# Last stage of a conditioned transformer block: o turned by DMA transposes instead of by TensorE

## The chip, the cores and the metric

The kernel runs on one core of a Trainium2 chip. The time is device microseconds of one execution of the whole program; of several runs the median counts. TensorE is called PE here, VectorE DVE, ScalarE ACT, GpSimd POOL, and SyncE, which issues the DMAs, SP.

## The reference

Two sequences of 1024 tokens with 288 features are rotated by a matrix that depends on a condition, and then go through one transformer block whose shifts, scales and gates come from the same condition. The part that matters here is the block's second half, after attention has given o, cut to its core:

```python
o = o.transpose(0, 2, 1, 3).reshape(B, N, H) @ w_proj + b_proj
x = x + g_msa[:, None, :] * o
xn2 = _ln(x) * (1 + sc_mlp[:, None, :]) + sh_mlp[:, None, :]
h = jax.nn.gelu(xn2 @ w1 + b1, approximate=True)
x = x + g_mlp[:, None, :] * (h @ w2 + b2)
```

H is 288 and the hidden width 1152. All data are fp32. A product of fp32 operands is computed from fp16 halves: each operand is split into a high half (its cast to fp16) and a low half (the rest, cast to fp16), and high x high, high x low and low x high are added up in PSUM.

## The kernel before

There are 16 tiles of 128 tokens. After attention the kernel holds o for all of them in SBUF, in rows (a token to a partition), in `o_tok`. The last stage goes over 8 chunks of two tiles each (n0 and n0+1, called j = 0 and 1), and every engine runs its own `chunk_c` for them, written out by hand by `pairs_of`. Semaphores tie the engines together; each engine takes its instructions in the order in which they are written.

In one chunk PE makes nine blocks of 128 hidden units (`c_up`, lines 1403 and 1404, seven matmuls each), ACT puts each through gelu (line 945) and casts it to its high half (line 948), DVE makes the low half (`split_hid`, line 1885), and PE multiplies with w2 (`c_down`, line 1414, 27 matmuls for each of the two tiles). DVE adds the residual (`c_result`, lines 1894 and 1899) and SP stores the tile.

Between these pieces lies the front half for the two tiles of the next chunk, n0+2 and n0+3. POOL copies a row tile of o to `o_row`, with its last 32 features three times (lines 685 and 686; one chunk earlier still). PE turns it in three 128-column pieces into PSUM bank 0 (`c_turn_o`, lines 1267 and 1268), after the hidden blocks 0 and 2. ACT copies it to SBUF (line 927, two instructions), POOL makes the halves in fp16 (`c_low`: two casts in line 701, two subtractions in lines 703 and 705), and PE multiplies with w_proj after the hidden blocks 5 and 7 (`c_project`, lines 1274 and 1275). DVE then gates (line 1854), adds the residual (1859) and takes the moments (1861, 1866), POOL takes the reciprocal deviation (710, 712), DVE normalises both tiles (1799, 1800), PE turns them in the midst of `c_down` (`c_turn_x`, again lines 1267 and 1268), ACT modulates (936), and DVE splits (`split_x`, lines 1877 to 1881). The next chunk's first `c_up` waits for that split. So the places of the hidden splits and of the front half on DVE stand in one order:

```python
for m in range(FF):
    split_hid(c_no, m)
    if b_next is not None and m == 5:
        c_residual(n0 + 2, 0, b_next, c_no + 1)
    if b_next is not None and m == 7:
        c_residual(n0 + 3, 1, b_next, c_no + 1)
```

The first two tiles go another way (`first_pieces`, beside the end of attention), which the change leaves as it is. Chunk 7 has no next chunk, so 14 tiles go through the steps above, in chunks 0 to 6.

Of the kernel before, what the change touches and what calls it, by code (L numbers as in the profile page):

```python
# [20 lines left out]
F16 = mybir.dt.float16  # L21
# [8 lines left out]
P128 = 128  # L30
# [100 lines left out]
def build(nc, x, x_t, cond_t, P, P_t, W_fold, b_fold, w_mod, b_mod_cols, b_mod, w_qkv, b_qkv, g_q, g_k,  # L131
          w_proj, b_proj, w1, b1_cols, w2, b2, out):
    with ExitStack() as ctx:
# [3 lines left out]
        def sem(name):  # L137
            return ctx.enter_context(nc.semaphore(name))
# [63 lines left out]
        x_gb2, gated2, y_out = (c_mem(2, H) for _ in range(3))  # L202

        o_row = arena2[:, 4096:4096 + 2 * TRIPLE].rearrange("p (j f) -> p j f", j=2)
        oT2 = arena2[:, 4800:4800 + 2 * 3 * P128].rearrange("p (j c t) -> p j c t", j=2, c=3)
        oT2_h = arena2[:, 5568:5952].bitcast(F16).rearrange("p (j c t) -> p j c t", j=2, c=3)
        oT2_l = arena2[:, 2944:3200].bitcast(F16).rearrange("p (j c t) -> p j c t", j=2, c=2)
        xn2T = arena2[:, 3200:3200 + 3 * CH].rearrange("p (c t) -> p c t", c=3)
        hid_h = arena2[:, 0:1152].bitcast(F16).rearrange("p (m t) -> p m t", m=FF)
        hid_l = arena2[:, 1152:2304].bitcast(F16).rearrange("p (m t) -> p m t", m=FF)  # L210
# [154 lines left out]
            sem("row_o"), sem("row_rcp_ready"), sem("row_done"))  # L365

        wproj_half, wproj_split = sem("wproj_half"), sem("wproj_split")
        ocast_ready, olow_step, olow_ready = sem("ocast_ready"), sem("olow_step"), sem("olow_ready")
        orow_ready, oT2_psum, oT2_ready = sem("orow_ready"), sem("oT2_psum"), sem("oT2_ready")
        proj_ready, gated_ready, x2_ready, stats2_ready, mv2_ready = (  # L370
            sem("proj_ready"), sem("gated_ready"), sem("x2_ready"), sem("stats2_ready"), sem("mv2_ready"))
        vareps2_ready, rstd2_ready, xn2_ready, xT2_psum, xT2_ready = (
# [13 lines left out]
        def wait(eng, s, value):  # L386

            if not isinstance(value, int) or value > 0:
                eng.wait_ge(s, value)
# [5 lines left out]
        def pairs_of(body):  # L395

            half = CHUNKS // B
            for c in range(CHUNKS):
                body(c, 2 * c, c // half, (c + 1) // half if c + 1 < CHUNKS else None)
# [16 lines left out]
        def where_shifted(eng, body):  # L416
            where(eng, flag_of(eng), True, body)
# [13 lines left out]
        def _(sp):  # L431
# [51 lines left out]
            sp.wait_ge(split_ready, 4 * GROUPS)  # L483
            sp.dma_start(w2_sb, w2.rearrange("(m p) n -> p m n", p=P128)).then_inc(w2_loaded, 16)
            out_t = out.rearrange("b (c j p) f -> (b c) p j f", p=P128, j=2)
            with sp.Fori(0, CHUNKS) as c:
                for j in range(2):
                    sp.wait_ge(y_ready[j], c + 1)
                    sp.dma_start(out_t[bass.ds(c, 1), :, j, :].rearrange("c p f -> p (c f)"), y_out[:, j, :]).then_inc(y_stored[j], 16)
            for j in range(2):  # L490
                sp.wait_ge(y_stored[j], 16 * CHUNKS)

# [2 lines left out]
        def _(pool):  # L495
# [187 lines left out]
            def copy_rows(t, j, b, ready):  # L683
                rest = o_tok[:, 4 * b + 3:4 * b + 4, bass.ds(t, 1), GW - REM:GW].rearrange("p g t f -> p (g t) f")
                pool.tensor_copy(thrice(o_row[:, j, :]), rest.broadcast_to([P128, PARTS - 1, REM])).then_inc(ready, 1)
                pool.tensor_copy(o_row[:, j, 0:H].rearrange("p (g f) -> p g f", g=4),
                                 o_tok[:, 4 * b:4 * b + 4, bass.ds(t, 1), :].rearrange("p g t f -> p g (t f)")).then_inc(ready, 1)

            def c_inputs(n, j, b):
                wait(pool, oT2_psum, n - 3)  # L690
                if n == TILES:
                    pool.wait_ge(o_ready, 2 * GROUPS)
                copy_rows(n - TILES * b, j, b, orow_ready)

            def c_low(n, j):

                low = slice(2 * REM, 3 * REM)
                pool.wait_ge(oT2_ready, n - 1)
                wait(pool, proj_ready, n - 3)
                for rows, cs in ((P128, slice(0, 2)), (PARTS * REM, slice(2, 3))):  # L700
                    pool.tensor_copy(oT2_h[0:rows, j, cs, :], oT2[0:rows, j, cs, :]).then_inc(ocast_ready, 1)
                pool.wait_ge(ocast_ready, 2 * n - 2)
                pool.tensor_tensor(oT2_l[:, j, :, :], oT2[:, j, 0:2, :], oT2_h[:, j, 0:2, :], ALU.subtract).then_inc(olow_step, 1)
                pool.wait_ge(olow_step, n - 1)
                pool.tensor_tensor(oT2_h[low, j, 2, :], oT2[low, j, 2, :], oT2_h[low, j, 2, :], ALU.subtract).then_inc(olow_ready, 1)
                pool.wait_ge(olow_ready, n - 1)

            def c_rstd(n, j):
                pool.wait_ge(mv2_ready, n - 1)
# [33 lines left out]
            pool.wait_ge(t_psum, 2 * HP * GROUPS)  # L743
            first_rows(first)
            where_shifted(pool, shifted_rows)
            for j in range(2):
                c_inputs(2 + j, j, 0)

            def chunk_c(c_no, n0, b, b_next):
                for j in range(2):  # L750
                    c_out_residual(c_no, n0 + j, j, b)
                if b_next is not None:
                    for j in range(2):
                        c_low(n0 + 2 + j, j)
                    for j in range(2):
                        if n0 + 4 + j < NT:
                            c_inputs(n0 + 4 + j, j, (n0 + 4) // TILES)
                    for j in range(2):
                        c_rstd(n0 + 2 + j, j)
# [5 lines left out]
        def _(act):  # L765
# [153 lines left out]
            act.activation(sqrt_out[:, :], eps_head[:, :], ACT.Gelu_apprx_tanh)  # L919


            def c_turn_o(n, j):
                banks = C_BANKS[j]
                act.wait_ge(oT2_psum, n - 1)
                wait(act, olow_ready, n - 3)
                for rows, cs in ((P128, slice(0, 2)), (PARTS * REM, slice(2, 3))):
                    ins = act.activation(oT2[0:rows, j, cs, :], ps[0:rows, banks[0], P128 * cs.start:P128 * cs.stop]
                                         .rearrange("p (c k) -> p c k", k=P128), ACT.Copy)
                ins.then_inc(oT2_ready, 1)

            def c_turn_x(n, j, b):
                banks = C_BANKS[j]
                act.wait_ge(xT2_psum, n - 1)
# [8 lines left out]
            def chunk_c(c_no, n0, b, b_next):  # L942
                for m in range(FF):
                    act.wait_ge(h_psum, FF * c_no + m + 1)
                    act.activation(hid[:, m, :], ps[:, 3 + m % 3, 0:CH], ACT.Gelu_apprx_tanh,  # L945
                                   scale=1.0 / W_SCALE, bias=b1_sb[:, m:m + 1]).then_inc(h_ready, 1)
                    act.wait_ge(h_ready, FF * c_no + m + 1)
                    act.activation(hid_h[:, m, :], hid[:, m, :], ACT.Copy).then_inc(hh_ready, 1)  # L948
                    if b_next is not None and m in (0, 2):
                        c_turn_o(n0 + 2 + m // 2, m // 2)  # L950
                if b_next is not None:
                    for j in range(2):
                        c_turn_x(n0 + 2 + j, j, b_next)
# [5 lines left out]
        def _(pe):  # L959
# [298 lines left out]
            def turn_o(g, i):  # L1258
                pe.wait_ge(oacc_ready, 2 * g + 1 + i)
                for t in range(4 * i, 4 * i + 4):  # L1260
                    mm = pe.transpose(ps[:, CHAIN, P128 * (t % 4):P128 * (t % 4) + P128], o_acc[:, P128 * t:P128 * t + P128],
                                      ident[:, :])
                mm.then_inc(oT_psum, 1)

            def turn_row(bank, row):
                for c in range(2):
                    pe.transpose(ps[:, bank, P128 * c:P128 * c + P128], row[:, P128 * c:P128 * c + P128], ident[:, :])
                return pe.transpose(ps[0:PARTS * REM, bank, 2 * P128:3 * P128], row[:, 2 * P128:TRIPLE], ident[:, :])  # L1268
# [107 lines left out]
                    first_piece(*FIRST_PIECES[v], redo)  # L1376
                first_ups(redo)

            def c_turn_o(n, j):
                banks = C_BANKS[j]  # L1380
                pe.wait_ge(orow_ready, 2 * n - 2)
                wait(pe, oT2_ready, n - 2)
                turn_row(banks[0], o_row[:, j, :]).then_inc(oT2_psum, 1)

            def c_project(n, j):
                pe.wait_ge(olow_ready, n - 1)
                wait(pe, xT2_ready, n - j - 2)
                project(C_BANKS[j][1], j).then_inc(proj_ready, 1)

# [32 lines left out]
            def chunk_c(c_no, n0, b, b_next):  # L1422
                for m in range(FF):
                    if c_no > 0 or m >= 2:
                        c_up(c_no, n0, m)
                    if b_next is not None:
                        if m == 0:
                            c_turn_o(n0 + 2, 0)
                        if m == 2:
                            c_turn_o(n0 + 3, 1)  # L1430
                        if m == 5:
                            c_project(n0 + 2, 0)
                        if m == 7:
                            c_project(n0 + 3, 1)
                c_down(c_no, 0, range(7))
                if b_next is not None:
                    c_turn_x(n0 + 2, 0)
                c_down(c_no, 0, range(7, FF))
                if b_next is not None:
                    c_turn_x(n0 + 3, 1)  # L1440
                c_down(c_no, 1, range(FF))
# [535 lines left out]
```

## Time and profile before

| what | value |
|---|---|
| median of three runs | 556.69 us (556.27 to 557.34) |
| profiled execution: its time, and its span | 555.49 us, 553.8 us |
| PE busy over the span | 531.6 us (96%) |
| ACT, DVE, POOL busy | 385.6, 318.1, 169.3 us |
| granted TensorE clock | 1.0 over the whole span |
| last stage (chunks 0 to 7) | 416.07 to 553.8 us |
| a chunk in the middle | 17.18 us, of which PE is busy 16.96 |

The span is the time from the first to the last record of the profiled execution; 1.7 us of its time lie around it. Matmuls overlap, so a PE that is busy all the time may still stand a little while for a semaphore; such waits are seen at its weight loads (PEld).

### The profile page before, as it was taken

What the parts mean: (1) busy time and instruction counts of PE and PEld (TensorE: products, weight loads), DVE (VectorE), ACT (ScalarE), POOL (GpSimd) and SP (SyncE); (2) the same over time, 40 slices, a digit from 0 to 9 for tenths busy, and PEclk for the clock granted to TensorE, in tenths of its full rate; (3) what the DMA queues carried; (4) which work ended last, traced back from release to release, by engine and by line L of the source; (5) the groups of instructions that cost most, each with busy time, mean ns of one, the idle gap of its engine ahead of it and who ended that gap; (6) DMA issues with size and microseconds to landing.
All of it is one profiled execution on the core that took longest, in us unless ns stands there. A gap on an engine that the chain in (4) does not pass through costs nothing.

```text
span 553.8 us, 11980 instructions
## 1 busy us (share of the span) xinstructions
PE 531.6 (96%) x4372; PEld 289.2 (52%) x4372; DVE 318.1 (57%) x1101; ACT 385.6 (70%) x661; POOL 169.3 (31%) x344
## 2 busy tenths in 40 slices
PE   4999999999998999999999999999999999999997
PEld 3666886666665222222222322222227887888886
DVE  3788887448898613131323225334366778877783
ACT  1002210368876999999999999999996655666553
POOL 5626351247875500000000000002016444555420
PEclk9999999999999999999999999999999999999999
DMA  7949000830000000030000000030000000000000
GB/s 174 219 107 281 15 6 3 32 44 2 2 2 0 2 1 2 1 99 21 1 1 1 1 2 1 2 97 0 2 1 3 24 22 22 13 12 22 22 22 22
DMA packets 10662, 18.09 MB, mean 33 GB/s; under 512 B 2154, under 2 KB 8747, under 8 KB 10316
## 3 DMA queue, kind: packets, MB, share of 16 engines
q1 hardware_dynamic: 10604, 17.32, 14.1%
q8 instruction: 36, 0.59, 0.4%
q14 instruction: 22, 0.18, 0.1%
HBM read 14.29 MB, written 2.36 MB: 30 GB/s over the span
## 4 chain that ended last, share of the span: by engine, by line
PE 36%; ACT 31%; issue 16%; DVE 13%; POOL 2%; DMA 0%; ACTq 0%; SPq 0%; POOLq 0%; DVEq 0%
ACT arena L905 24%; PE ps L988 4%; PE ps L1403 3%; PE ps L974 3%; PE ps L1253 3%; PE ps L1414 3%; PE ps L1166 2%; ACT arena L945 2%; PE ps L1239 2%; PE ps L1016 2%; PE ps L990 2%; ACT arena L948 2%; PE ps L1095 1%; DVE arena L1880 1%; PE ps L1001 1%
## 5 line engine op out<-in xcount | busy, mean ns | idle before, releaser
L905 ACT ACTIVATE arena<-ps 128x1024 f32<-128x1024 f32 x256 | 235.0, 1292 | 0.8 <-PE ps L1239 0.7
L1253 PE MATMUL ps<-arena,v_op 128*32 128x512 f32 x1024 | 136.2, 604 | 0.4 <-ACT arena L905 0.4
L1239 PE MATMUL ps<-arena 64*128 64x512 f16 x512 | 84.7, 384 | 6.0 <-DVE qkn L1596 0.7
L1239 PEld LDWEIGHTS ps<-arena 64*128 64x128 f16 x512 | 20.4, 93 | 94.1 <-ACT arena L905 86.7
L1403 PE MATMUL ps<-arena 128*128 128x256 f16 x432 | 57.2, 272 | 0.5
L1663 DVE COPY o_acc<-ps 128x512 f32<-128x512 f32 x16 | 11.1, 691 | 79.4 <-PE ps L1253 79.4
L1414 PE MATMUL ps<-arena 128*128 128x288 f16 x288 | 56.5, 286 | 0.0
L659 POOL COPY v_op<-v_all 128x576 f32 (+1 forms) x8 | 5.4, 671 | 166.4 <-PE ps L1253 166.4
L945 ACT ACTIVATE arena<-ps,b_sb 128x256 f32<-128x256 f32 x72 | 33.4, 464 | 29.7 <-PE ps L1404 29.7
L1885 DVE TENSOR_TENSOR arena<-arena 128x256 f16<-128x256 f32 x72 | 38.1, 549 | 21.9 <-ACT arena L948 21.1
L1403 PEld LDWEIGHTS ps<-arena 128*128 128x128 f16 x432 | 41.4, 97 | 8.8 <-DVE arena L1881 2.7
L1166 PE MATMUL ps<-arena 128*128 128x288 f16 x192 | 42.6, 289 | 0.7 <-POOL arena L637 0.7
L1414 PE MATMUL ps<-v_all,arena 128*128 128x288 f16 x144 | 41.2, 286 | 0.0
L1253 PEld LDWEIGHTS ps<-arena,v_op 128*32 128x32 f32 x1024 | 20.3, 108 | 39.9 <-issue 38.3
L1620 DVE COPY arena<-ps 128x1024 f16<-128x1024 f16 x16 | 11.0, 689 | 38.0 <-PE ps L1173 38.0
L974 PE MATMUL ps<-z_row,arena 64*64 64x64 f32 x126 | 28.0, 324 | 4.4 <-DVE arena L1475 4.1
L1414 PEld LDWEIGHTS ps<-arena 128*128 128x128 f16 x288 | 28.2, 98 | 6.7
L948 ACT ACTIVATE arena<-arena 128x256 f16<-128x256 f32 x72 | 30.0, 417 | 2.3
L1166 PE MATMUL ps<-wqkv_low,arena 128*128 128x288 f16 x96 | 27.5, 287 | 0.0
L988 PEld LDWEIGHTS ps<-arena 64*64 64x64 f32 x126 | 18.3, 204 | 17.1 <-DVE arena L1495 13.2
L1173 PEld LDWEIGHTS ps<-ident,arena 128*128 128x128 f16 x256 | 14.4, 98 | 24.2 <-issue 23.3
L936 ACT ACTIVATE arena<-ps,mod_cols 128x128 f32<-128x128 f32 (+1 forms) x42 | 15.5, 450 | 16.2 <-PE ps L1268 16.2
(243 smaller groups left out, 967.7 us busy)
## 6 DMA issues: line engine op xcount, KB each, us to landing
arena<-in_W_fold SPq DMA_DIRECT2D x1, 2304.0 KB, 17.9
x_sb<-in_x SPq DMA_DIRECT2D x2, 1152.0 KB, 10.7
out<-arena SPq DMA_DIRECT2D x16, 144.0 KB, 1.8
arena<-in_w_mod SPq DMA_DIRECT2D x1, 1944.0 KB, 27.0
qkn<-in_w SPq DMA_DIRECT2D x1, 1296.0 KB, 6.5
qkn<-in_x_t SPq DMA_DIRECT2D x1, 1152.0 KB, 7.9
v_all<-in_x_t SPq DMA_DIRECT2D x1, 1152.0 KB, 7.8
qkn<-in_w SPq DMA_DIRECT2D x1, 1152.0 KB, 5.8
```

What stands on the lines that cost most here:

```text
L905: act.activation(prob[:, u % 8, :], ps[:, slot:slot + 2, :].rearrange("p a q -> p (a q)"), ACT.Exp, scale=HD ** -0.5).then_inc(exp_done, 1)
L936: ins = act.activation(xn2T[0:rows, c, P128 * j:P128 * j + P128], ps[0:rows, banks[2], P128 * c:P128 * c + P128], ACT.Identity, scale=mod_ ...
L945: act.activation(hid[:, m, :], ps[:, 3 + m % 3, 0:CH], ACT.Gelu_apprx_tanh, scale=1.0 / W_SCALE, bias=b1_sb[:, m:m + 1]).then_inc(h_ready, 1)
L948: act.activation(hid_h[:, m, :], hid[:, m, :], ACT.Copy).then_inc(hh_ready, 1)
L974: pe.matmul(Z[0:D, k + 1:k + 1 + D], z_col, z_row[:, k + 1:k + 1 + D], start=False, stop=False, skip_group_check=True).then_inc(z_ready, 1)
L988: pe.matmul(M[0:D, k + 1:D], cols, rows[:, k + 1:D], start=False, stop=False, skip_group_check=True).then_inc(m_ready, 1)
L1166: pe.matmul(to, xs[:, j, c, :], w[:, c, cols], start=(c == i == 0), stop=False)
L1239: mm = pe.matmul(ps[:, 2 * (n % SLOTS) + e, :], qk_op[rows, 1 - g % 2, 1, h, P128 * kt:P128 * kt + P128], qk_op[rows, 1 - g % 2, 0, h, 512 ...
L1253: mm = pe.matmul(ps[32 * h:32 * h + 32, PV, :], v_op[:, g % 2, kt, h, :], prob[:, (2 * w + h // 2) % 8, 512 * (h % 2):512 * (h % 2) + 512] ...
L1403: pe.matmul(to, w[:, c, cols], xs[:, c, :], start=(c == i == 0), stop=False)
L1414: mm = pe.matmul(ps[:, 6 + j, 0:H], h[:, m, tokens], w[:, m, :], start=(m == i == 0), stop=(m == FF - 1 and i == 2))
L1885: dve.tensor_tensor(hid_l[:, m, :], hid[:, m, :], hid_h[:, m, :], ALU.subtract).then_inc(hl_ready, 1)
```

## The change

POOL splits o in rows, straight from `o_tok`: it casts the 288 features to fp16 (the high halves), copies the last 32 again, and subtracts to get the low halves. A row of `o_split` holds the high halves, the last 32 features in the three forms that the projection's third piece needs, 32 columns of ones for the bias, and the low halves of the first 256 features, 640 fp16 columns in all. One DMA with `transpose=True` on SP's queue turns them into `oT2`, five blocks of 128 x 128, from SBUF to SBUF. `c_turn_o` of PE, `c_turn_o` of ACT and `c_low` of POOL are gone, with their semaphores. The projection waits for the DMA. SP's loop over the stores becomes code that is written out, with two transposes ahead of the stores of each chunk.

```diff
+            def turn_o(n, j):
+                sp.wait_ge(osplit_ready, n - 1)
+                wait(sp, proj_ready, n - 3)
+                sp.dma_start(oT2[:, j, :, :], o_split[:, j, 0:5 * P128], transpose=True).then_inc(oT2_turned[j], 16)
+
+            def chunk_c(c_no, n0, b, b_next):
                 for j in range(2):
-                    sp.wait_ge(y_ready[j], c + 1)
-                    sp.dma_start(out_t[bass.ds(c, 1), :, j, :].rearrange("c p f -> p (c f)"), y_out[:, j, :]).then_inc(y_stored[j], 16)
+                    if c_no == 0:
+                        turn_o(n0 + 2 + j, j)
+                for j in range(2):
+                    if n0 + 4 + j < NT:
+                        turn_o(n0 + 4 + j, j)
+                for j in range(2):
+                    sp.wait_ge(y_ready[j], c_no + 1)
+                    sp.dma_start(out_t[c_no, :, j, :], y_out[:, j, :]).then_inc(y_stored[j], 16)
...
             def c_inputs(n, j, b):
-                wait(pool, oT2_psum, n - 3)
+                wait(pool, oT2_turned[j], 16 * ((n - 2 - j) // 2))
                 if n == TILES:
                     pool.wait_ge(o_ready, 2 * GROUPS)
-                copy_rows(n - TILES * b, j, b, orow_ready)
-            def c_low(n, j):
...
+                pool.tensor_copy(high, rows).then_inc(ohigh_ready, 1)
+                pool.tensor_copy(o_split[:, j, H:H + REM], rest)
+                pool.wait_ge(ohigh_ready, n)
+                pool.tensor_tensor(o_split[:, j, 3 * P128:3 * P128 + H].rearrange("p (g f) -> p g f", g=4), rows, high, ALU.subtract)
+                pool.tensor_tensor(o_split[:, j, H + REM:3 * P128 - REM], rest, o_split[:, j, H - REM:H], ALU.subtract).then_inc(osplit_ready, 1)
...
                 if b_next is not None:
-                    for j in range(2):
-                        c_low(n0 + 2 + j, j)
                     for j in range(2):
                         if n0 + 4 + j < NT:
                             c_inputs(n0 + 4 + j, j, (n0 + 4) // TILES)
...
                     act.activation(hid_h[:, m, :], hid[:, m, :], ACT.Copy).then_inc(hh_ready, 1)
-                    if b_next is not None and m in (0, 2):
-                        c_turn_o(n0 + 2 + m // 2, m // 2)
...
             def c_project(n, j):
-                pe.wait_ge(olow_ready, n - 1)
+                pe.wait_ge(oT2_turned[j], 16 * ((n - j) // 2))
...
                         c_up(c_no, n0, m)
                     if b_next is not None:
-                        if m == 0:
-                            c_turn_o(n0 + 2, 0)
-                        if m == 2:
-                            c_turn_o(n0 + 3, 1)
```

On ACT, at the start of a chunk in the middle of the last stage, this stands in a row before (945 is gelu, 948 the cast to the high half, 927 the copy of a turned o tile):

```order
L945 ACTIVATE arena<-ps,b_sb 128x256
L948 ACTIVATE arena<-arena 128x256
L927 ACTIVATE arena<-ps 128x256
L927 ACTIVATE arena<-ps 96x128
L945 ACTIVATE arena<-ps,b_sb 128x256
L948 ACTIVATE arena<-arena 128x256
L945 ACTIVATE arena<-ps,b_sb 128x256
L948 ACTIVATE arena<-arena 128x256
L927 ACTIVATE arena<-ps 128x256
L927 ACTIVATE arena<-ps 96x128
```

and this at the same place in the changed kernel, where gelu has line 946 and the cast 949:

```order
L946 ACTIVATE arena<-ps,b_sb 128x256
L949 ACTIVATE arena<-arena 128x256
L946 ACTIVATE arena<-ps,b_sb 128x256
L949 ACTIVATE arena<-arena 128x256
L946 ACTIVATE arena<-ps,b_sb 128x256
L949 ACTIVATE arena<-arena 128x256
```

The four copies that stood among the first three hidden blocks are gone, and gelu and cast alternate without a break. On PE the turns after the hidden blocks 0 and 2 go in the same way.

On SP, the loop of the stores read before:

```order
L489 ISA [waits y_ready0]
L489 DMA out<-arena 128x288
L489 ISA [waits y_ready1]
L489 DMA out<-arena 128x288
L486 REGISTER_ALU
L486 COMPARE_AND_BRANCH
```

and the same place, chunks 0 and 1, reads in the changed kernel:

```order
L491 DMA_TRANSPOSE arena<-arena 128x5x128 [waits osplit_ready] x2
L491 DMA_TRANSPOSE arena<-arena 128x5x128 [waits proj_ready,osplit_ready] x2
L502 DMA out<-arena 128x288 [waits y_ready0]
L502 DMA out<-arena 128x288 [waits y_ready1]
L491 DMA_TRANSPOSE arena<-arena 128x5x128 [waits proj_ready,osplit_ready] x2
L502 DMA out<-arena 128x288 [waits y_ready0]
L502 DMA out<-arena 128x288 [waits y_ready1]
```

The transposes for the tiles of the chunk after next stand ahead of a chunk's stores, and each waits for the projection that has read the same half of `oT2` last.

## Rows read from the trace of the kernel before

**Rows 1.** The page, part 1: busy us (share of the span) x instructions.
```profile
PE 531.6 (96%) x4372; PEld 289.2 (52%) x4372; DVE 318.1 (57%) x1101; ACT 385.6 (70%) x661; POOL 169.3 (31%) x344
```

**Rows 2.** Busy time by chunk: stretch, its us, engines, clock, DMA share, GB/s.
```profile
451.02:468.20 17.18, 16.96 (x144) 13.99 (x144) 13.51 (x34) 10.41 (x28) 8.48 (x18) 1.00 0.06 19
...
519.72:536.69 16.97, 16.90 (x143) 13.98 (x143) 13.31 (x34) 10.41 (x28) 7.01 (x14) 1.00 0.06 19
```

**Rows 3.** Chain that ended last, the chunk from 451.02: start us, us, what.
```profile
452.83 0.52 ACT arena L927 x2
...
457.42 0.42 ACT arena L948
...
458.41 0.46 DVE x_cur L1854
...
463.20 0.44 PE ps L1267 x2
...
468.20 0.28 PE ps L1403
```

**Rows 4.** Timeline of the same chunk, PE: start, us, engine, line, idle before.
```profile
451.02 0.55 PEld L1403 LDWEIGHTS ps<-arena 128*128 128x128 f16 x6 [0.38 <-DVE arena L1881]
...
451.80 0.38 PE L1267 MATMUL ps<-ident,arena 128*128 128x128 f32 x2
...
452.13 0.82 PE L1403 MATMUL ps<-arena 128*128 128x256 f16 x6
...
456.30 0.90 PE L1274 MATMUL ps<-arena 128*128 128x288 f16 x6
...
457.04 0.29 PE L1275 MATMUL ps<-arena 98*128 98x288 f16 x1
...
463.20 0.20 PEld L1267 LDWEIGHTS ps<-ident,xn_c 128*128 128x128 f32 x2 [0.45 <-DVE xn_c L1800]
```

**Rows 5.** Timeline of the same chunk, ACT: gelu of hidden blocks 0, 3 and 5.
```profile
452.00 0.47 ACT L945 ACTIVATE arena<-ps,b_sb 128x256 f32<-128x256 f32 x1 [3.18 <-PE ps L1404]
...
455.30 0.46 ACT L945 ACTIVATE arena<-ps,b_sb 128x256 f32<-128x256 f32 x1
...
456.93 0.46 ACT L945 ACTIVATE arena<-ps,b_sb 128x256 f32<-128x256 f32 x1
```

**Rows 6.** Timeline of the same chunk, DVE: split of hidden blocks 0, and 3 to 5.
```profile
452.95 0.42 DVE L1885 TENSOR_TENSOR arena<-arena 128x256 f16<-128x256 f32 x1 [1.02 <-ACT arena L948]
...
456.25 2.24 DVE L1885 TENSOR_TENSOR arena<-arena 128x256 f16<-128x256 f32 x3 [0.60 <-ACT arena L948]
```

**Rows 7.** POOL's groups in the last stage, by line and shape: count, busy us, mean ns.
```profile
L703 POOL TENSOR_TENSOR arena<-arena 128x256 f16<-128x256 f32 x14 | 9.5, 681 | 1.1
...
L705 POOL TENSOR_TENSOR arena<-arena 32x128 f16<-32x128 f32 x14 | 6.8, 488 | 1.1
...
L701 POOL CAST arena<-arena 128x256 f16<-128x256 f32 x14 | 5.8, 414 | 6.1 <-ACT arena L927 5.0 <-POOL arena L705 1.0
L686 POOL COPY arena<-o_tok 128x288 f32<-128x288 f32 x12 | 5.6, 466 | 0.0
...
L685 POOL COPY arena<-o_tok 128x64 f32<-128x64 f32 x12 | 4.2, 347 | 0.4
```

**Rows 8.** Timeline, POOL: first copy for tile 2, and last step before the halves.
```profile
408.21 0.24 POOL L685 COPY arena<-o_tok 128x64 f32<-128x64 f32 x1 [0.44 <-issue]
...
452.01 0.79 POOL L718 TENSOR_TENSOR arena<-x_cur,gate_bias 128x288 f32<-128x288 f32 x1 [2.73 <-DVE arena L1899]
```

**Rows 9.** Timeline, PE: the projections of tiles 2 and 3 in chunk 0.
```profile
421.94 0.90 PE L1274 MATMUL ps<-arena 128*128 128x288 f16 x6
...
424.34 0.90 PE L1274 MATMUL ps<-arena 128*128 128x288 f16 x6
```

**Rows 10.** DMA issues: out<-in, queue, count, KB each, median us to landing.
```profile
out<-arena SPq DMA_DIRECT2D x16, 144.0 KB, 1.8
...
gate<-o_acc SPq DMA_DIRECT2D x4, 144.0 KB, 11.6
...
arena<-arena SPq DMA_DIRECT2D x1, 54.0 KB, 1.9
```

More of the change, by code:

```diff
@@ L204, in build @@
         o_row = arena2[:, 4096:4096 + 2 * TRIPLE].rearrange("p (j f) -> p j f", j=2)
-        oT2 = arena2[:, 4800:4800 + 2 * 3 * P128].rearrange("p (j c t) -> p j c t", j=2, c=3)
-        oT2_h = arena2[:, 5568:5952].bitcast(F16).rearrange("p (j c t) -> p j c t", j=2, c=3)
-        oT2_l = arena2[:, 2944:3200].bitcast(F16).rearrange("p (j c t) -> p j c t", j=2, c=2)
+        o_split = arena2[:, 4800:5472].bitcast(F16).rearrange("p (j f) -> p j f", j=2)
+        oT2 = arena2[:, 5472:6112].bitcast(F16).rearrange("p (j c t) -> p j c t", j=2, c=5)
+        oT2_h, oT2_l = oT2[:, :, 0:3, :], oT2[:, :, 3:5, :]
         xn2T = arena2[:, 3200:3200 + 3 * CH].rearrange("p (c t) -> p c t", c=3)
@@ L367, in build @@
         wproj_half, wproj_split = sem("wproj_half"), sem("wproj_split")
-        ocast_ready, olow_step, olow_ready = sem("ocast_ready"), sem("olow_step"), sem("olow_ready")
-        orow_ready, oT2_psum, oT2_ready = sem("orow_ready"), sem("oT2_psum"), sem("oT2_ready")
+        ohigh_ready, osplit_ready = sem("ohigh_ready"), sem("osplit_ready")
+        oT2_turned = [sem(f"oT2_turned{j}") for j in range(2)]
         proj_ready, gated_ready, x2_ready, stats2_ready, mv2_ready = (
@@ L485, in _ @@
             out_t = out.rearrange("b (c j p) f -> (b c) p j f", p=P128, j=2)
-            with sp.Fori(0, CHUNKS) as c:
-                for j in range(2):
-                    sp.wait_ge(y_ready[j], c + 1)
-                    sp.dma_start(out_t[bass.ds(c, 1), :, j, :].rearrange("c p f -> p (c f)"), y_out[:, j, :]).then_inc(y_stored[j], 16)
+            def turn_o(n, j):
[3 more added lines that the diff above has]
+            def chunk_c(c_no, n0, b, b_next):
+                for j in range(2):
+                    if c_no == 0:
[6 more added lines that the diff above has]
+                    sp.dma_start(out_t[c_no, :, j, :], y_out[:, j, :]).then_inc(y_stored[j], 16)
+            pairs_of(chunk_c)
             for j in range(2):
@@ L689, in c_inputs @@
             def c_inputs(n, j, b):
-                wait(pool, oT2_psum, n - 3)
+                wait(pool, oT2_turned[j], 16 * ((n - 2 - j) // 2))
                 if n == TILES:
                     pool.wait_ge(o_ready, 2 * GROUPS)
-                copy_rows(n - TILES * b, j, b, orow_ready)
-            def c_low(n, j):
[L697 to L706, printed above, removed]
+                t = n - TILES * b
+                rows = o_tok[:, 4 * b:4 * b + 4, bass.ds(t, 1), :].rearrange("p g t f -> p g (t f)")
+                rest = o_tok[:, 4 * b + 3:4 * b + 4, bass.ds(t, 1), GW - REM:GW].rearrange("p g t f -> p (g t f)")
+                high = o_split[:, j, 0:H].rearrange("p (g f) -> p g f", g=4)
+                pool.tensor_copy(high, rows).then_inc(ohigh_ready, 1)
[3 more added lines that the diff above has]
+                pool.tensor_tensor(o_split[:, j, H + REM:3 * P128 - REM], rest, o_split[:, j, H - REM:H], ALU.subtract).then_inc(osplit_ready, 1)
             def c_rstd(n, j):
@@ L745, in _ @@
             where_shifted(pool, shifted_rows)
+            pool.memset(o_split[:, :, 3 * P128 - REM:3 * P128], 1.0).then_inc(ohigh_ready, 1)
             for j in range(2):
@@ L919, in _ @@
             act.activation(sqrt_out[:, :], eps_head[:, :], ACT.Gelu_apprx_tanh)
[L922 to L929, printed above, removed]
             def c_turn_x(n, j, b):
@@ L1377, in row_attention @@
                 first_ups(redo)
[L1379 to L1383, printed above, removed]
             def c_project(n, j):
-                pe.wait_ge(olow_ready, n - 1)
+                pe.wait_ge(oT2_turned[j], 16 * ((n - j) // 2))
                 wait(pe, xT2_ready, n - j - 2)
```

## The prediction

> **What bounds the kernel now.** The page's first part shows PE busy for 96% of the span [rows 1], which says only that it is the engine to look at. The busy times by chunk show that each of the chunks that the change touches takes about 17.2 us, of which PE is busy nearly all, while ACT and DVE have 7 and 4 us to spare [rows 2]. By that alone a chunk would get shorter by the PE time that goes, and by nothing else. The chain of waits says more. Inside a chunk it does not run along PE: it goes through ACT's gelus and its copies of the turned o (452.83), by the cast of hidden block 5 (457.42) to DVE's gating of tile n0+2 (458.41), along DVE to the turn of the normalised tile (463.20), and by DVE again to the next chunk's first matmul (468.20) [rows 3]. PE keeps pace with this chain and stands at just two places: its weight loads sit idle for 0.45 us before the turn at 463.20 and 0.38 us before the chunk's first matmul [rows 4], both times for DVE. So a chunk has two nearly equal limits, PE's stream and a loop over ACT and DVE. A change pays in full only if it shortens both. From here on t counts from a chunk's first matmul, at 451.02.
>
> **The change part by part.**
>
> PE. Each turn of o holds PE from 451.80 to the next hidden block at 452.13 [rows 4], 0.33 us. Two go in each chunk: 0.66 us. The chunks are seven, so PE alone is worth 7 x 0.66 = 4.6 us.
>
> ACT. Two pairs of copies go, 0.52 us a pair [rows 3], both ahead of hidden block 3. Without a copy between, two gelus in a row (blocks 3 to 5) take 456.93 - 455.30 = 1.63, so 0.815 each [rows 5]. Block 0's gelu starts at t = 0.98. Five steps of 0.815 put block 5's at 5.06, where it was 5.91. PE delivers in time for it, since the projection that follows block 5 started at 5.28 and now starts at 5.28 - 0.66 = 4.62 [rows 4]. The cast of block 5 ended 0.91 after its gelu began (457.84 against 456.93) [rows 3, 5], so DVE can split block 5 at about 6.0.
>
> DVE. The gating of n0+2 stands behind that split. An undisturbed split took 0.42 us, and the three before the gating took 2.24, 0.75 each, while POOL was at work [rows 6]. If POOL is done by t = 6.0 the gating starts at 6.0 + 0.05 + 0.42 = 6.47 instead of 7.39 (458.41), 0.92 sooner; if not, at 6.80, 0.59 sooner. The projection it also needs ends at 457.33 less 0.66, t = 5.65 [rows 4], so it is no longer what is late. From the gating to the turn it is 4.79 us of DVE work in its order (463.20 - 458.41), and from there to the next chunk 5.00 [rows 3]; the change touches neither.
>
> POOL. Two casts and two subtractions a tile go, and two copies turn into four instructions that read o in rows. The trace of before has none of this shape. By the nearest rows [rows 7] the cast of 288 columns costs as the copy of 288, 0.466 (0.414 for 256); the 32-column copy at most the 64-column one, 0.347; the subtraction of 288 columns 0.681 x 288/256 = 0.766; the one of 32 at most 0.488, what 128 columns took. That is 2.07 at most, 4.13 for two tiles. POOL is free for it when its residual step ends, at t = 0.99 + 0.79 = 1.78 [rows 8], so it ends at 5.9 at the latest, just before 6.0. Behind it stands the reciprocal deviation, which DVE's moments ask for only after t = 8. I therefore take 0.92 a chunk, and 0.59 as the lower end. The Trainium skill (Advanced Engine Details and Errata, GPSIMD Details) says that POOL shares a read and a write interface with DVE and conflicts with DVE instructions that have two SBUF inputs; the split is such an instruction and the trace agrees (0.75 beside POOL, 0.42 alone). By that rule alone, with POOL still running, the sum would go by 0.59.
>
> With 0.92 the turn at 463.20 moves to t = 11.26. PE was ready 0.45 before 12.18, and is now ready 0.66 earlier, at 11.07. So DVE's loop stays the limit by a little, and the saving is 0.92, not 0.66: the PE time, and about half of PE's wait. Seven chunks give **6.4 us**; the lower end is 7 x 0.59 = 4.1.
>
> SP and the DMA. Nothing in the trace turns data by DMA. Call the time of one transpose, from issue to landing, D. What hides it: tile n0+4 may be turned once projection n0+2 has ended (t = 5.65) and is needed by the projection a chunk later (16.3 + 4.62 = 20.9), so D may be 15 us for one; tile n0+5 has its projection 2.4 us later on both sides. SP's queue holds two of them a chunk, and they must not take more than a chunk together: 2D below 16.3, D below 8.1. In chunk 0 the halves for tile 2 exist at 408.2 + 0.3 + 2.1 = 410.6 [rows 8] (0.3 for the ones, a small fill, by the 64-column copy in rows 7), and the projections ask for them at 421.94 - 0.66 = 421.3 and 424.34 - 0.66 = 423.7 [rows 9], so D may be 10.7 for the first and 2D 13.1 for both, 6.5 each. The stores behind the transposes wait for results at t = 14 and later, so they wait for nothing new. Bounds for D: a plain 144 KB transfer lands in 1.8 us, a 54 KB one inside SBUF in 1.9; the slowest transfers inside SBUF, of 144 KB from single partitions, in 11.6 [rows 10]. D of 160 KB lies between, and I take the near end, 2 to 6 us, as all 128 partitions take part on both sides. Then the DMA costs nothing: the chunk's hidden blocks and down products, 16.3 us of PE, lie over both. At 11.6 the cover is gone: a chunk is 23.2 us, 6.0 more than now.
>
> Sum: 7 x 0.92 = 6.4 off the profiled execution, 555.49 to 549.1. That execution is 1.2 below the median of the runs, 556.69, so I put the same difference to the median: **550.3**.
>
> **The rivals.**
>
> *More than the chain says.* If DVE gets ahead because POOL finishes early, PE's two waits go altogether: at most 0.66 + 0.45 + 0.38 = 1.49 a chunk. Against it: the 5.00 from the turn to the next chunk is DVE work that isn't touched. With some 1.2 a chunk, 8.4 in all: 548.3. Chance 0.08.
>
> *POOL stays in DVE's way.* Its four instructions run longer than the rows say, so all splits before the gating run at 0.75 and the gating is held up by more than one of them. Then 0.2 to 0.5 a chunk: 553 to 555.3. For it: the splits beside POOL in rows 6. Chance 0.14.
>
> *No change.* The projection is held up by the DMA by about as much as ACT and PE save: D of 8.1 to 8.6. Chance 0.05, 556.7.
>
> *Slower, by the DMA.* The transposes occupy the queue for longer than the projections leave it, from D = 8.6 upwards. With D = 11.6 the steady chunks cost 6 x 6.0, and chunk 0 another 2 x 11.6 - 13.1 = 10.1, some 46 us: 603. For it: 81,920 elements of two bytes change places in each, which no plain transfer here does, and one kind of transfer inside SBUF does take 11.6. Against it: those four were single rows copied to all partitions, issued together. The Trainium skill (VectorE: DVE Perf Modes, The three transpose paths) gives 1309 ns for a 128 x 128 block by DMA against 390 on TensorE, and advises TensorE where the result may lie in PSUM; by it I estimate 5 x 1.3 = 6.5 us a tile, dearer than PE's turn and still under cover. No run here shows its figure for the DMA, and for PE the trace has 0.33 for three blocks. Chance 0.15.
>
> **How the numbers follow.** The forecast of 4.1 to 6.4 (550.3 to 552.6) has 0.58, the rivals 0.08, 0.14, 0.05 and 0.15. The range runs from 548.3 to 555.4: it holds the forecast, the first two rivals and their bounds, 0.80. The likeliest one's own is 549.5 to 553. A difference of 0.2%, 1.1 us, is about what a measurement of this kernel can tell from none. Faster by more: 0.80, within: 0.05, slower: 0.15.
>
> **What would show it.** Each chunk near 16.3 us in the busy times; gelu of block 5 about 5.1 us after the chunk's first matmul, and the gating at 6.5; no record of PE waiting at the projections for a DMA; weight loads that still wait 0.2 to 0.4 us for DVE before the turn and at the chunk's start; POOL's four instructions at 2.1 us a tile or less; DMA transposes that land in under 6.5 us. The prediction is wrong if the projections wait for the queue, which would show in every chunk, or if the gating comes 6.8 us or more after the chunk's start because the splits run at 0.75.

## The result, and the profile after

| | before | after |
|---|---|---|
| median of four runs | 556.63 us (556.27 to 557.34) | 549.39 us (548.13 to 549.99) |
| profiled execution, its span | 555.49, 553.8 us | 549.21, 547.5 us |
| last stage, first to last record | 416.08 to 553.8: 137.7 us | 416.97 to 547.5: 130.5 us |
| a chunk in the middle | 17.18 us | 16.16 us |

The ratio is 0.9875 (95% interval 0.9854 to 0.9896), so 1.25% faster. The medians differ by 7.2 us, against 6.4 forecast; the time lies in the range, and just under the forecast's own 549.5 to 553. The last stage alone is 7.2 us shorter: 1.2 in chunk 0, 1.0 in each of chunks 1 to 5, 0.8 in chunk 6 and 0.1 in chunk 7. The two profiled executions differ by 6.3 only, because the work ahead of the stage, which the change doesn't touch, took 0.9 us longer in the second. Over all the runs here the stage began between 413.7 and 417.7 us, so below the lengths of chunks are compared.

Busy time by chunk after (stretch, its us, PE, PEld, DVE, ACT, POOL, clock, DMA share, GB/s), for the same chunk as in [rows 2]:

```profile
449.72:465.88 16.16, 16.09 (x137) 13.34 (x137) 13.13 (x34) 9.57 (x24) 7.09 (x14) 1.00 0.16 41
```

PE stands for 0.07 us of a chunk where it stood for 0.22. The chain that ended last, in this chunk (start us, us, what), shows where the rest went; [rows 3] had ACT's copies and DVE in these places:

```profile
449.72 0.83 PE ps L1396 x6
...
454.51 0.74 PE ps L1273 x6
...
458.54 2.58 PE ps L1407 x21
461.11 0.22 PE ps L1266 x2
...
462.21 0.47 DVE arena L1883
...
465.40 0.44 DVE arena L1870
...
465.88 0.28 PE ps L1396
```

From the chunk's first matmul to the turn of the normalised tile and on to the end of the first tile's down products (462.21) the chain is PE alone. ACT is not in it any more. Only the tail is DVE's, as before: result, splits, next chunk. At the turn itself, on PE's timeline, the weight load comes 0.07 us after the one before it, where it was idle for 0.45 [rows 4], and ahead of its matmul:

```profile
460.70 0.10 PEld L1407 LDWEIGHTS ps<-arena 128*128 128x128 f16 x1
460.87 0.23 PEld L1266 LDWEIGHTS ps<-ident,xn_c 128*128 128x128 f32 x2
...
460.95 0.38 PE L1266 MATMUL ps<-ident,xn_c 128*128 128x128 f32 x2
```

DVE in the same chunk (timeline; line 1874 is `split_hid`, 1843 the gating), and POOL's groups (count, busy us, mean ns):

```profile
455.71 0.43 DVE L1874 TENSOR_TENSOR arena<-arena 128x256 f16<-128x256 f32 x1 [0.34 <-ACT arena L949]
456.06 0.45 DVE L1843 SCALAR_TENSOR_TENSOR x_cur<-ps,gate 128x288 f32<-128x288 f32 x1
```

```profile
L716 POOL TENSOR_TENSOR arena<-o_tok,arena 128x288 f16<-128x288 f32 x14 | 10.4, 741 | 0.0
...
L713 POOL CAST arena<-o_tok 128x288 f16<-128x288 f32 x14 | 5.9, 424 | 0.0
L717 POOL TENSOR_TENSOR arena<-o_tok,arena 128x32 f16<-128x32 f32 x14 | 5.4, 388 | 0.0
L714 POOL CAST arena<-o_tok 128x32 f16<-128x32 f32 x14 | 5.3, 376 | 0.0
```

The gating begins at 456.06 - 449.72 = 6.34 (forecast 6.47, before 7.39), behind a split that ran undisturbed, 0.43. POOL takes 0.741 + 0.424 + 0.388 + 0.376 = 1.93 a tile. On SP's queue the DMA issues show (count, median us to landing), and the instruction on SP itself (duration ns min/median/max, first and last start):

```profile
arena<-arena SPq DMA_TRANSPOSE x14, 2.5
```

```profile
L491 SPq DMA_TRANSPOSE arena<-arena x14: 1199/1201/2079, 410.7 to 506.3; - x14
```

A transpose of 160 KB lands 2.5 us after its issue (4.3 at most, once; the others 2.4 to 3.3), and no wait of PE names a DMA.

### The profile page after: what moved, and what is told of

It reads as the page before. It is cut to its first block, busy times and chain, and to the rows that moved or that the text cites. A ratio compares the mean times of both kernels' runs of the same rounds, so it can differ in the third digit from the quotient of the medians.

```text
span 547.5 us, 11764 instructions
## 1 busy us (share of the span) xinstructions
PE 526.2 (96%) x4330; PEld 285.1 (52%) x4330; DVE 316.4 (58%) x1101; ACT 379.7 (69%) x633; POOL 159.1 (29%) x317
## 4 chain that ended last, share of the span: by engine, by line
PE 48%; ACT 25%; issue 15%; DVE 8%; POOL 2%; DMA 0%; ACTq 0%; SPq 0%; POOLq 0%; DVEq 0%
ACT arena L915 24%; PE ps L1396 9%; PE ps L1407 5%; PE ps L987 4%; PE ps L973 3%; PE ps L1252 3%; PE ps L1165 3%; PE ps L1238 2%; PE ps L1015 2%; PE ps L989 2%; PE ps L1273 2%; PE ps L1397 1%; PE ps L1094 1%; DVE arena L1869 1%; PE ps L1000 1%
## 5 line engine op out<-in xcount | busy, mean ns | idle before, releaser
L1874 DVE TENSOR_TENSOR arena<-arena 128x256 f16<-128x256 f32 x72 | 35.6, 509 | 17.2 <-ACT arena L949 15.8
L987 PEld LDWEIGHTS ps<-arena 64*64 64x64 f32 x126 | 18.3, 205 | 17.1 <-DVE arena L1484 13.1
L987 PE MATMUL ps<-arena 64*64 64x63 f32 (+62 forms) x126 | 25.3, 290 | 0.8 <-DVE arena L1488 0.7
```

Source lines behind the costliest of these rows:

```text
L987: pe.matmul(M[0:D, k + 1:D], cols, rows[:, k + 1:D], start=False, stop=False, skip_group_check=True).then_inc(m_ready, 1)
L1874: dve.tensor_tensor(hid_l[:, m, :], hid[:, m, :], hid_h[:, m, :], ALU.subtract).then_inc(hl_ready, 1)
```

## The experiments

### The copies, the turns, and both put back

Three kernels put back what the change took from ACT and from PE, as work whose result nobody uses. The first puts back ACT's four copies per chunk:

```diff
                     act.activation(hid_h[:, m, :], hid[:, m, :], ACT.Copy).then_inc(hh_ready, 1)
+                    if b_next is not None and m in (0, 2):
+                        old_copies(m // 2)
```

> The changed kernel with ScalarE's four copies per chunk put back after the casts of hidden blocks 0 and 2 (they read PSUM bank 0 and write unused memory, their result is not used, and they wait for nothing). Theory: the gain came mainly from the loop over ScalarE and VectorE. The copies put the gelu of block 5 back from 5.06 to about 5.9 us after a chunk's first matmul and VectorE's gating from 6.3 to 7.2 or 7.3, so a chunk grows from 16.16 to 17.0 or 17.1 us and the whole by 6 us to about 555. Rival, that TensorE's own 0.66 us a chunk are the gain and ScalarE had time to spare: the chunk grows by the wait that came back at most, 0.36, and the whole by 2.5 us or less, to 552 or below.

The second puts back PE's six transposes per chunk:

```diff
                     if b_next is not None:
+                        if m in (0, 2):
+                            turn_row(0, xn_c[:, m // 2, :])
                         if m == 5:
```

> The changed kernel with TensorE's two turns per chunk put back after hidden blocks 0 and 2 (six transposes into PSUM bank 0, whose result nobody uses). Theory: after the change the chain inside a chunk is TensorE's stream up to the turn of the normalised tile, with no slack, so all of 2 x 0.33 = 0.66 us comes back: a chunk of 16.8 us and 4.6 us more in all, about 554. Rival, the one of the prediction's sum, that VectorE's loop is still the limit by about 0.2 us: a chunk of 16.6 and 3.2 us more, about 552.6.

The third has both, the copies waiting for the turns:

```diff
+            def old_copies(n, j):
+                act.wait_ge(old_turned, n - 1)
...
+            def old_turn(n, j):
+                wait(pe, old_copied, 2 * (n - 2))
+                turn_row(0, xn_c[:, j, :]).then_inc(old_turned, 1)
```

> The changed kernel with both put back, ScalarE's copies waiting for TensorE's turns as in the kernel before (result not used); what stays of the change is GpSimd's split in rows and the DMA transposes. Theory of two parallel limits: the chunk is as long as with the copies alone or a little more, 17.0 to 17.2 us and 555 to 557 us in all, so what the two cost one by one (0.9 and 0.66) doesn't add up. Rival, costs in series: 16.16 + 0.9 + 0.66 = 17.7 us a chunk and 560 in all. It also tells what GpSimd's part alone is worth, by the difference to the kernel before.

Measured: 554.3, 554.0 and 555.2 us (ratios to the kernel before 0.9977, 0.9957 and 0.9988; intervals 0.9959 to 0.9996, 0.9937 to 0.9978, 0.9978 to 0.9998). With the copies, the chain in a chunk reads

```profile
447.77 0.83 PE ps L1404 x6
...
449.67 0.43 ACT arena L946 x2
...
451.72 0.43 ACT arena L946 x2
...
454.96 0.46 DVE x_cur L1851
...
459.76 0.44 PE ps L1274 x2
...
464.75 0.28 PE ps L1404
```

It goes through the copies to a gating at 454.96 - 447.77 = 7.19, as expected, and a chunk takes 16.98 (17.0 or 17.1 was expected). With the turns it goes along PE without a break to the turn of the normalised tile:

```profile
452.66 0.22 PE ps L1266 x2
...
454.53 0.22 PE ps L1266 x2
...
461.19 2.58 PE ps L1407 x21
463.77 0.22 PE ps L1266 x2
...
468.54 0.28 PE ps L1396
```

Its next chunk starts at 485.35, 16.81 us later. The lengths of a chunk, side by side:

| halves of o by | PE's turns | ACT's copies | chunk, us |
|---|---|---|---|
| POOL, after the turn (kernel before) | yes | yes | 17.18 |
| POOL in rows, DMA | yes | yes | 16.99 |
| POOL in rows, DMA | no | yes | 16.98 |
| POOL in rows, DMA | yes | no | 16.81 |
| POOL in rows, DMA (kernel after) | no | no | 16.16 |

This is what two limits side by side look like. Taking the turns from PE while ACT's copies stay gains nothing (16.99 to 16.98); taking the copies while the turns stay gains 0.18; taking both gains 0.83. So the rival of the first run (PE's time is the gain, 0.36 at most from ACT) falls, that of the second (0.2 us of slack on PE) falls as well, 0.65 of 0.66 came back, and costs in series, 17.7, fall too.

The first row against the second, 0.19, is what came of POOL's part of the change. The kernel before shows where it lay. Of the three splits in the 2.24 us of [rows 6] only the last, block 5's, stands right ahead of the gating, and it ran beside POOL's copies of the next rows of o, not beside the halves. In chunk 6 POOL makes the halves as ever but has no more rows to copy:

```profile
457.87 0.62 DVE L1885 TENSOR_TENSOR arena<-arena 128x256 f16<-128x256 f32 x1
...
457.79 0.42 POOL L686 COPY arena<-o_tok 128x288 f32<-128x288 f32 x1
...
526.56 0.42 DVE L1885 TENSOR_TENSOR arena<-arena 128x256 f16<-128x256 f32 x1
526.90 0.45 DVE L1854 SCALAR_TENSOR_TENSOR x_cur<-ps,gate 128x288 f32<-128x288 f32 x1
```

There the split takes 0.42 instead of 0.62, the gating comes at 526.90 - 519.72 = 7.18 instead of 7.39, and the chunk takes 16.97 [rows 2], as with both put back (16.98 in that kernel's chunk 6). So the halves beside the earlier splits cost a chunk nothing; the copies beside block 5's split cost it the 0.2.

### The first result behind the splits

After the change one wait is left in a chunk, 0.38 us at its first weight load, for DVE. This run puts `c_result` of the first tile behind the two splits:

```diff
-                c_result(n0, 0, b, c_no)
                 if b_next is not None:
                     for j in range(2):
                         split_x(n0 + 2 + j, j)
+                c_result(n0, 0, b, c_no)
                 c_result(n0 + 1, 1, b, c_no)
```

> The changed kernel with VectorE's result of a chunk's first tile moved behind the two splits of the normalised tiles, which the next chunk's first matmul waits for. Theory: the weight loads' wait of 0.38 us at a chunk's start is VectorE's, and the two result instructions (0.95 us) stand in its way; without them the splits end before TensorE has done the down products, the wait goes, and a chunk takes 15.9 us: about 1.7 us off, 547.6. Rival, that the splits are held by ScalarE's modulation or that the result is needed early elsewhere (by GpSimd's residual step or the store): no change or a chunk longer than 16.2.

Measured: 546.76 us (545.99 to 547.05), ratio 0.9830 (0.9807 to 0.9853), the fastest here. PE's chain shows the chunk boundary without DVE:

```profile
461.50 3.31 PE ps L1407 x27
464.81 0.22 PE ps L1396 x2
```

A chunk takes 15.91 us (448.74 to 464.65), as expected, so the rival falls. The chunks give 1.7 us of the 2.6 between the two medians; in the profiled executions the last stage also began 0.5 us sooner. The same edit in the kernel before:

> The kernel before (turns by TensorE) with VectorE's result of a chunk's first tile moved behind the two splits, as in the earlier run of that name on the changed kernel. Theory: the wait at a chunk's start is independent of the turns of o, so it goes here too: a chunk of 16.93 instead of 17.18 us, 1.7 us off in all. Rival: the loop over ScalarE and VectorE takes it back and the chunk stays above 17.1.

Measured: 554.06 us, ratio 0.9954 (0.9936 to 0.9972), a chunk of 16.92. Its chain:

```profile
453.34 0.52 ACT arena L927 x2
...
463.71 0.44 PE ps L1267 x2
...
465.32 3.31 PE ps L1414 x27
```

The front of the chunk is as it was, with ACT's copies and the turn 12.17 us after the chunk's start (12.18 before); only the tail has become PE's, and this rival falls too. The tail's wait, worth 0.25 us a chunk in both kernels, is independent of the way in which o is turned.

### GpSimd at work for longer

```diff
                 pool.tensor_tensor(o_split[:, j, 3 * P128:3 * P128 + H].rearrange("p (g f) -> p g f", g=4), rows, high, ALU.subtract)
+                for i in range(2):
+                    spare = arena2[:, 4096 + 144 * (2 * j + i):4240 + 144 * (2 * j + i)].bitcast(F16)
+                    pool.tensor_tensor(spare.rearrange("p (g f) -> p g f", g=4), rows, high, ALU.subtract)
```

> The changed kernel with GpSimd's subtraction of 288 columns done twice more per tile, into unused memory (result not used). GpSimd is then at work until about 8.1 us after a chunk's first matmul instead of 5.4, so VectorE's split of block 5, which stands ahead of the gating, runs beside it. Theory (the price of the prediction's second rival): that split takes 0.73 instead of 0.43 us, the gating moves from 6.34 to about 6.65, the turn of the normalised tile from 11.23 to 11.4, and a chunk takes 16.3 to 16.4 us, 1.1 to 1.5 more in all. Rival, that TensorE's stream hides it or that the two engines don't slow each other: 16.16.

Measured: 552.49 us, ratio 0.9925 (0.9905 to 0.9945), a chunk of 16.76: 0.60 more, where 0.15 to 0.25 was expected. DVE and POOL in a chunk that starts at 450.80:

```profile
456.79 0.43 DVE L1877 TENSOR_TENSOR arena<-arena 128x256 f16<-128x256 f32 x1 [0.39 <-ACT arena L952]
457.13 0.45 DVE L1846 SCALAR_TENSOR_TENSOR x_cur<-ps,gate 128x288 f32<-128x288 f32 x1
...
458.75 1.32 DVE L1877 TENSOR_TENSOR arena<-arena 128x256 f16<-128x256 f32 x2
459.99 0.44 DVE L1846 SCALAR_TENSOR_TENSOR x_cur<-ps,gate 128x288 f32<-128x288 f32 x1
```

```profile
456.80 1.00 POOL L716 TENSOR_TENSOR arena<-o_tok,arena 128x288 f16<-128x288 f32 x1
457.77 1.64 POOL L719 TENSOR_TENSOR arena<-o_tok,arena 128x288 f16<-128x288 f32 x2
```

The place was wrong. The split of block 5 came just ahead of a subtraction of POOL: it ran in 0.43, the subtraction took 1.00 instead of 0.73, and the first gating kept its 6.33. The splits of blocks 6 and 7 met POOL's subtractions and took 1.32 together instead of 0.74 (0.94 the first), and the second gating came at 9.19 instead of 8.56. The rival that PE hides it falls: the wait of the weight loads before the turn, gone after the change, was back with 0.69. Chunk 6 of the same execution, where POOL has no tile to split, takes 16.16. What costs here is a subtraction of POOL that has begun when DVE's split comes; POOL's copies did the same to block 5's split in the kernel before. That POOL is done by then is a condition of the gain.

### More transposes on the queue

```diff
+                for i in range(2):
+                    sp.dma_start(spare, o_split[:, j, 0:5 * P128], transpose=True).then_inc(spare_turned, 16)
+                    sp.wait_ge(spare_turned, 16 * (2 * (n - 2) + i + 1))
                 sp.dma_start(oT2[:, j, :, :], o_split[:, j, 0:5 * P128], transpose=True).then_inc(oT2_turned[j], 16)
```

> The changed kernel with two more transposes ahead of each, into unused memory, each waited for, so that a tile takes 3 x 2.5 = 7.5 us on the DMA queue. Theory (the bound of the prediction, 8.1 us a tile): two tiles take 15.0 us and lie under a chunk of 16.16, so the chunks stay at 16.16; only chunk 0, where 13.1 us were there for both, is about 2 us longer: 551 to 552 in all. Rival, that the traffic or the queue itself delays something (the stores, GpSimd's next split behind the transpose): every chunk longer than 16.2.

> The same with four more transposes, 5 x 2.5 = 12.5 us a tile. Theory: the queue is the bound, a chunk takes 2 x 12.5 = 25 us where tiles are turned for a later chunk, TensorE waits at both projections, and the whole takes 6 x 8.8 + 12 = 65 us more, about 614. Rival, that the queue has more cover than the bound says (the tiles are turned a chunk ahead): chunks well under 25 us.

Measured: with three transposes a tile 555.18 us (550.14 to 556.56), ratio 0.9964 (0.9935 to 0.9992); with five 615.14 us, ratio 1.106 (1.102 to 1.110). With three, five of the six later chunks take 16.16 us and one 16.56, so some 15 us of queue a chunk are hidden. In the long one the rival's mechanism came true: two of the six transposes just ahead landed late, 4.5 and 3.0 us after their issue, POOL waited 2.35 us for the half of `o_split` that they read, and its work then lay beside block 5's split and the residual (0.64 and 0.68 us instead of 0.42 and 0.46), 0.4 in all.

```profile
461.68 0.42 POOL L718 CAST arena<-o_tok 128x288 f16<-128x288 f32 x1 [2.35 <-DMA arena<-arena]
...
461.74 0.64 DVE L1879 TENSOR_TENSOR arena<-arena 128x256 f16<-128x256 f32 x1 [0.39 <-ACT arena L954]
...
462.78 0.68 DVE L1853 TENSOR_TENSOR x_cur<-x_cur,x_sb 128x288 f32<-128x288 f32 x1
```

But chunk 0 takes 22.84 instead of 16.59: 6.3 more, not 2. PE's one wait there, and chunk 0 in stretches (us, PE, PEld, DVE, ACT, POOL, clock, DMA share, GB/s):

```profile
427.62 1.09 PEld L1278 LDWEIGHTS ps<-arena 128*128 128x128 f16 x6 [3.54 <-DMA arena<-arena]
```

```profile
416.75:424.00 7.25, 7.25 (x70) 6.41 (x67) 4.31 (x11) 5.42 (x14) 3.02 (x6) 1.00 0.34 73
424.00:427.60 3.60, 0.37 (x4) 0.09 (x1) 1.76 (x5) 1.31 (x4) 0.00 (x0) 0.86 0.20 46
427.60:431.00 3.40, 3.37 (x15) 2.25 (x16) 1.38 (x3) 0.00 (x0) 2.17 (x6) 0.50 0.46 89
431.00:435.00 4.00, 4.00 (x25) 2.86 (x24) 1.73 (x6) 0.89 (x2) 0.74 (x2) 0.70 0.42 88
435.00:439.59 4.59, 4.51 (x39) 3.46 (x36) 3.52 (x11) 2.21 (x6) 0.91 (x1) 1.00 0.27 61
```

The projection of tile 3 waits 3.5 us, 1.6 longer than expected (six transposes from 410.5 to 427.6 are 2.85 each, not 2.5: two of them landed 4.1 and 4.0 us after their issue). In the 7.4 us after that wait the clock is granted at 0.50 and then 0.70. By single microseconds that is 0.50 up to 433 and 1.00 from 434; it had fallen inside the wait. The last 2.7 us of the 6.3 go there. That is the profiled execution, at 555.64; no trace shows how the shortest of the eight, 550.14, went. With five, six chunks (437.99 to 588.38) take 25.07 us each on average (23.98 to 26.70), as expected, and the rival of more cover falls. PE waits for the DMA at both projections of chunk 0, and from then on once a chunk, at the second:

```profile
PEld ps L1278 <- DMA arena<-arena: 51.6, 8, 8.8
```

(The columns are us in total, times and the longest.)

## Why the prediction was right

**The two limits.** Right, and the heart of it. The chain through ACT's copies and DVE's gating stood beside PE's stream; the table of five kernels shows that either alone keeps a chunk at 16.8 to 17.0, and that the gain needs both.

**PE, 0.66 a chunk.** Right: putting the turns back costs 0.65.

**ACT and DVE.** Right in its steps: block 5's gelu at 454.78 - 449.72 = 5.06 (forecast 5.06), the gating at 6.34 (6.47), the turn at 460.95 - 449.72 = 11.23 (11.26). The gating came 1.05 sooner, not 0.92: 0.85 by the gelus and 0.20 by block 5's split. The forecast let the gating begin 0.47 after that split does; it begins 0.35 after (455.71 to 456.06).

**The sum.** Mis-sized by a little: 1.02 a chunk, not 0.92. The term of the turn at 11.26 took PE to be ready at 11.07 and DVE to stay late by 0.2. PE gets there at 11.23: of the 0.45 that its weight load sat idle [rows 4] PE lost 12.18 - 0.66 - 11.23 = 0.29, since a weight load that doesn't wait starts ahead of its matmul anyway. And what follows a turn that hasn't waited is 4.93 long instead of 5.00. So the saving is all of PE's time and all that it lost at the turn, 0.66 + 0.29 + 0.07 = 1.02. Of the signs, the weight load that still waits 0.2 to 0.4 us for DVE came at the chunk's start (0.38) and not before the turn. DVE would have been ready at about 6.34 + 4.79 = 11.13, so after the change PE, not DVE, is the limit up to the turn, by 0.1; the run with the turns agrees, since no slack came out. That the turn was forecast so closely is partly luck: 11.26 was DVE's time, and what is measured is PE's.

**POOL.** Right as a bound: 1.93 a tile, of 2.07 at most, and the split of block 5 ran alone. The two 32-column instructions were put at 0.347 and 0.488 at most and took 0.376 and 0.388; each costs nearly what the cast of 288 columns costs (0.424). The rival that POOL stays in DVE's way put the price at 0.75 a split, the mean of three that took 0.94, 0.64 and 0.62. Block 5's, the last and the one that counts, ran beside POOL's copies in the kernel before; when POOL worked on in the changed kernel, the price lay at blocks 6 and 7, 0.60 a chunk. The rule of the Trainium skill on the shared interface (Advanced Engine Details and Errata, GPSIMD Details) agrees with the trace for these splits, which have two inputs in SBUF: 0.94 beside a subtraction of POOL, 0.62 beside a copy, 0.39 to 0.43 alone.

**The DMA.** Right: D is 2.5, in the lower half of 2 to 6, and the bound of 8.1 us a tile held from both sides as far as was tried: 7.5 is hidden in five of six steady chunks, 12.5 is the limit of them, and nothing between was run. By the Trainium skill's 1309 ns for a 128 x 128 block (VectorE: DVE Perf Modes, The three transpose paths) I estimate 6.5 for five blocks one by one; the trace has 2.5 for the five in one DMA, so here they don't add up.

**The rivals.** No change and slower needed a queue that was three times as slow. More than the chain says: 7.2 lies between the forecast's 6.4 and its 8.4, since PE's wait before the turn did go; the one at a chunk's start stayed until DVE's order was changed.

## What to carry to other kernels

Where PE is busy for 96% and the chain of waits runs through other engines all the same, as here, look for two limits of nearly one length: an edit that shortens one gained 0.00 or 0.18 us a chunk, both together 0.83. Work out the price for both. Read a wait from the matmuls, not from the weight loads alone. A transfer of 2.5 us cost nothing where its result was asked for a chunk later; its cover was about the chunk divided by the transfers in it, less where the pipeline starts. When one loop has been shortened, read the chain again: the next wait, for DVE at a chunk's start, was worth 0.25 us a chunk for an exchange of two lines. And within one trace, compare a chunk that lacks a piece of work with one that has it: chunk 6 showed what POOL's copies cost before any experiment.

## What the runs showed of the hardware

A DMA transpose of 128 x 640 fp16 inside SBUF landed 2.5 us after its issue (2.4 to 4.3) and held SP for 1.2 us. After PE had stood for 3.5 us at a transpose, its clock was granted at 0.50 of full (1.2 instead of 2.4 GHz) over the next 3.4 us and until 433, and at 1.00 from 434, so that in the profiled execution a wait of 3.5 us cost 6.3. POOL and DVE's splits held each other up, and in the cases below the one that began second paid. A split took 0.94 us instead of 0.39 beside a subtraction of POOL that had begun, 0.62 instead of 0.42 beside a copy and 0.64 beside a cast. Where the split began first it kept its 0.43, and POOL's subtraction took 1.00 instead of 0.73.
